# A recurrent attention kernel: squares written to the bank of their sum, a new order of some steps, and two banks for the attention product in the last steps

**Profile.** How to read it: one execution, slowest core, us unless ns; L and a number is a source line. 1 busy time by engine, 2 the same in 40 slices (tenths; PEclk the granted TensorE clock), 3 DMA queues, 4 the chain that set the end, 5 groups by cost and what they waited for, 6 DMA issues and landing times. The chain is left out here.

```text
span 1956.4 us, 27497 instructions
## 1 busy us (share of the span) xinstructions
PE 1867.9 (95%) x8024; PEld 1402.3 (72%) x8024; DVE 1395.5 (71%) x2425; ACT 1074.7 (55%) x2124; POOL 1089.2 (56%) x858
## 2 busy tenths in 40 slices
PE   5999999999999999999999999999999999999996
PEld 4766777777777777777777777777777777777774
DVE  5576767677777777777677867777676777777674
ACT  4555555555555555565555555555555556555642
POOL 3345555555655555555566555565555555555564
PEclk9999999999999999999999999999999999999998
DMA  6321111110211111021343111111111102121112
GB/s 222 119 88 64 54 54 60 38 64 27 80 32 64 48 43 59 30 77 38 124 141 104 58 50 58 39 59 54 54 59 38 64 27 80 32 65 48 54 60 81
DMA packets 69593, 127.66 MB, mean 65 GB/s; under 512 B 7504, under 2 KB 8096, under 8 KB 69536
## 3 DMA queue, kind: packets, MB, share of 16 engines
q1 hardware_dynamic: 68880, 125.33, 19.8%
q0 software_dynamic: 656, 1.64, 0.3%
HBM read 114.10 MB, written 12.85 MB: 65 GB/s over the span
## 5 line engine op out<-in xcount | busy, mean ns | idle before, releaser
L469 PE MATMUL pO<-wh,yq 128*128 128x512 f32 (+1 forms) x1032 | 349.5, 399 | 5.6 <-POOL yq L1378 5.6
L1373 POOL TENSOR_TENSOR yw<-yw,s 128x512 f32<-128x512 f32 x128 | 164.4, 1285 | 324.9 <-ACT yw L767 324.9
L1035 DVE TENSOR_TENSOR sq<-yw,sq 128x512 fp32r<-128x512 f32 x128 | 200.3, 1565 | 93.2 <-ACT sq L767 91.7
L1046 DVE SCALAR_TENSOR_TENSOR dec<-pS,scal,dec 128x128 f32<-128x128 f32 x512 | 144.0, 344 | 171.1 <-PE pS L469 127.5
L767 ACT ACTIVATE yw<-pY 128x512 f32<-128x512 f32 x128 | 76.9, 601 | 327.9 <-PE pY L469 305.8
L1378 POOL TENSOR_TENSOR yq<-yw,yq 128x512 fp32r<-128x512 f32 x128 | 171.0, 1336 | 133.9 <-ACT yq L767 133.9
L469 PE MATMUL pQ<-xh,wh 128*128 128x512 f32 x512 | 240.3, 469 | 0.0
L469 PEld LDWEIGHTS pO<-wh,yq 128*128 128x128 f32 (+1 forms) x1032 | 196.1, 190 | 52.1 <-issue 6.0
L1353 POOL TENSOR_SCALAR_AFFINE_SELECT dec<-gb 128x512 f32<-128x512 f32 x128 | 83.2, 650 | 244.6 <-issue 139.1
L1369 POOL TENSOR_TENSOR qe<-q,eg 128x512 f32<-128x512 f32 x128 | 214.5, 1676 | 5.4 <-POOL q L1359 5.4
L469 PE MATMUL pG<-xh,wh 128*128 128x512 f32 x512 | 215.8, 421 | 0.0
(11 more groups left out here) (185 smaller groups left out, 4088.5 us busy)
## 6 DMA issues: line engine op xcount, KB each, us to landing
raw<-wstream SPq DMA_DIRECT2D x224, 256.0 KB, 3.9
gb<-decay_rows SPq DMA_DIRECT2D x128, 256.0 KB, 3.5
acc<-x SPq DMA_DIRECT2D x16, 256.0 KB, 8.2
fg<-gate_layer SPq DMA_DIRECT2D x16, 256.0 KB, 3.1
fx<-x SPq DMA_DIRECT2D x16, 256.0 KB, 3.8
out<-fg SPq DMA_DIRECT2D x16, 256.0 KB, 2.1
x_hi<-xh SPq DMA_DIRECT2D x2, 1024.0 KB, 4.8
x_lo<-xl SPq DMA_DIRECT2D x2, 1024.0 KB, 7.4
```

The costliest lines, as they stand in the source:

```text
L469: return nc.tensor.matmul(o, l, r, start=start, stop=stop)
L1035: return tt(o, whole, hi.bitcast(F32), ALU.subtract)
L1046: last = stt(out=dec[:, c], in0=pS[:, c], scalar=scal_v[:, DT, s, h:h + 1], in1=dec[:, c], op0=ALU.mult, op1=ALU.mult)
L1373: tt(heads(yw[:, :]), heads(yw[:, :]), chunk_of(s_v, s), ALU.mult).then_inc(g_t, 1)
```

**Timings so far.**

| | before |
|---|---|
| time, median of 3 runs | 1958.32 us (1956.59 to 1961.05) |
| time of the profiled execution | 1958.16 us, span 1956.4 us |
| TensorE matmul busy | 1867.9 us, 95% of the span |
| VectorE busy | 1395.5 us, 71% |
| ScalarE busy | 1074.7 us, 55% |
| GpSimd busy | 1089.2 us, 56% |
| mean granted TensorE clock | 0.994 of full speed |
| DMA engines | 127.66 MB moved |

**Computes.**

```python
q, k = _apply_rope(hidden @ Wq.T, cos, sin), _apply_rope(hidden @ Wk.T, cos, sin)
v = hidden @ Wv.T
scores = jnp.einsum('bhnid,bhnjd->bhnij', qc, kc)
decay = jnp.where(causal, jnp.exp(G[..., :, None] - G[..., None, :]), 0.0)
y_intra = jnp.einsum('bhnij,bhnjd->bhnid', scores * decay, xc)
cstates = jnp.einsum('bhnjd,bhnje->bhnde', k_dec, xc)
...
_, prev = lax.scan(step, init, (chunk_decay, cstates))       # state = state * dec + cs
y_inter = jnp.einsum('bhnid,bhnde->bhnie', qc * jnp.exp(G)[..., None], prev)
y = y_intra + y_inter
rms = jnp.sqrt(jnp.mean(jnp.square(y), axis=-1, keepdims=True) + RMS_EPS)
y = y / rms * gnorm_w
gate = hidden @ Wg.T
y = y * (gate * jax.nn.sigmoid(gate))
s = y @ Wo.T
...
return x + s * g        # g: the silu of a dense layer with LoRA terms
```

**Patch.** ScalarE writes the squares of the attention product to the bank pZ instead of the SBUF tile yw; VectorE's subtraction that makes their low half reads them there. ScalarE's wait for the high and low halves of the gated tile before moves from the squares to the first write of yw behind them. In the steps of all groups, the transposes of the keys stand behind the query projection instead of before it, ScalarE's copy of the keys stands behind the high half of the gated tile, and VectorE makes the weighted values before the rope. In the last group of the last batch, steps 5 to 7 (`s > CU`) have an order of their own: the chunk state and the sum of squares stand ahead of the output product, ScalarE makes the squares ahead of the high half of the gated tile, GpSimd makes the mask ahead of the low half, and the attention product of steps 5 and 7 goes to the bank pG, so that it waits for the gated tile of two steps before and for the last clamp that read pG.

```diff
@@ -258,6 +258,10 @@
         def slot_of(k):
 
             return WO + NEXT.index(k)
+
+        def y_bank(s, last):
+
+            return pG if last and s > CU and s % 2 == 1 else pY
 
         def prologue_order():
 
@@ -535,11 +539,15 @@
                     last = nc.tensor.transpose(pK[:, cols], vT[:, cols], ident)
                 last.then_inc(pe_vt, 1)
 
-            def attention(t, s, k, u):
+            def attention(t, s, k, u, last_group):
+                pY = y_bank(s, last_group)
                 pe.wait_ge(v_sf, after(t))
                 if s % CU == 0:
                     pe.wait_ge(a_v, after(u))
-                pe.wait_ge(v_yg, after(t - 1))
+                if last_group and s > CU:
+                    pe.wait_ge(v_yg, after(t - 2)); pe.wait_ge(v_gc, after(t - (s - CU) - 1 + CU))
+                else:
+                    pe.wait_ge(v_yg, after(t - 1))
                 intra = mm(pY[:, :], chunk(v32, s), dec[:, :], True, s == 0)
                 if s == 0:
                     intra.then_inc(pe_y, 1)
@@ -594,18 +602,24 @@
                     late = first and s == 0
                     if not late:
                         scores(t, s, u)
-                    if ahead and h == 2:
-                        keys_transpose(un, usb)
                     if end and not last and s == CU:
                         pe.wait_ge(x_back[0], 32)
                     if j > 0 and isinstance(g, int) and g == 0 and s == 0:
                         pe.wait_ge(x_back[1], 32)
                     if ahead:
                         queries(t + CU, h, usb, weights(2 * h))
+                        if h == 2:
+                            keys_transpose(un, usb)
                         gates_begin(t + CU, h, usb, weights(2 * h + 1))
                     if late:
                         scores(t, s, u)
-                    attention(t, s, K + s, u)
+                    attention(t, s, K + s, u, last)
+                    if not ahead and s > CU:
+                        if s < KEPT:
+                            chunk_state(K + s, s, u)
+                        sum_squares(t)
+                        output(t - 1, None)
+                        continue
                     if ahead:
                         gates_end(h, usb)
                     if not late:
@@ -795,10 +809,9 @@
                              bias=ahead_v[:, NEG, cc, h:h + 1])
                 last.then_inc(a_dec, 1)
 
-            def y_square(t):
+            def y_square(t, pY):
                 act.wait_ge(pe_y, after(t))
-                act.wait_ge(a_yh, after(t - 1)); act.wait_ge(g_yl, after(t - 1))
-                f(yw[:, :], pY[:, :], ACT.Square).then_inc(a_y2, 1)
+                f(pZ[:, :], pY[:, :], ACT.Square).then_inc(a_y2, 1)
 
                 f(sh[:, :], pY[:, :], ACT.Square).then_inc(a_y2h, 1)
 
@@ -819,6 +832,7 @@
             def rms(t):
 
                 act.wait_ge(pe_ss, after(t))
+                act.wait_ge(a_yh, after(t - 1)); act.wait_ge(g_yl, after(t - 1))
                 f(yw[:, :], pZ[:, :], ACT.Ln, scale=1.0 / D, bias=eps_rms).then_inc(a_ln, 1)
                 act.wait_ge(a_ln, after(t))
                 f(yw[:, :], yw[:, :], ACT.Exp, scale=-0.5).then_inc(a_r, 1)
@@ -869,12 +883,14 @@
                             w_hi(G, N, m, k)
                     if nxt:
                         exp_cum(t + 1, s + 1, T)
+                    if ahead and h == 3:
+                        values_t(un)
+                    if last and s > CU:
+                        y_square(t, y_bank(s, last))
+                    if not (first and s == 0):
+                        y_hi(t - 1)
                     if ahead and h == 2:
                         keys(un, usb, K - 1 if s < CU else K + CU - 1)
-                    if ahead and h == 3:
-                        values_t(un)
-                    if not (first and s == 0):
-                        y_hi(t - 1)
                     if new and s > 0:
                         if s < 5:
                             act.wait_ge(pe_g, after(T + CU + s - 2))
@@ -886,7 +902,8 @@
                             act.wait_ge(pe_g, after(T + CU + 3))
                         for k, m in new:
                             w_hi(G, N, m, k)
-                    y_square(t)
+                    if not (last and s > CU):
+                        y_square(t, pY)
                     if nxt:
                         next_decay(t + 1, s + 1, G)
                     if s == 0:
@@ -1090,7 +1107,7 @@
                                op0=ALU.mult, op1=ALU.add)
                 last.then_inc(v_st, 1)
 
-            def gated(t):
+            def gated(t, pY):
                 dve.wait_ge(g_t, after(t))
                 stt(out=yw[:, :], in0=pY[:, :], scalar=gnc[:, 0:1], in1=yw[:, :], op0=ALU.mult, op1=ALU.mult
                     ).then_inc(v_yg, 1)
@@ -1141,14 +1158,14 @@
                         scalars(ahead, 0, j + 1 if end else j, 0 if end else g + 1, v_neg)
                     decayed_scores(t, s)
                     if not (first and s == 0):
-                        gated(t - 1)
+                        gated(t - 1, y_bank((s - 1) % CH, last and s > 0))
                     if s == 1:
                         for k, m in o_late:
                             w_lo(N + m, SLOT[m], k)
+                    if s < KEPT:
+                        weighted_values(K + s, s, U + s // CU)
                     if look:
                         rope(t + CU, usb)
-                    if s < KEPT:
-                        weighted_values(K + s, s, U + s // CU)
                     if s > 0:
                         for k, m in new:
                             w_lo(N + m, SLOT[m], k)
@@ -1160,7 +1177,7 @@
                             dve.wait_ge(fin_m, after(j * CH - 1))
                             nc.vector.memset(acc[:, (CH - 1) * 512:CH * 512], 0.0)
                     dve.wait_ge(a_y2, after(t)); dve.wait_ge(a_y2h, after(t))
-                    minus(sl[:, :], yw[:, :], sh[:, :]).then_inc(v_y2l, 1)
+                    minus(sl[:, :], pZ[:, :], sh[:, :]).then_inc(v_y2l, 1)
                     if look:
                         gate_clamp(t + CU)
                     if look and h == 1:
@@ -1171,7 +1188,7 @@
                         for k, m in new:
                             w_lo(N + m, SLOT[m], k)
                 if last:
-                    gated(T + CH - 1)
+                    gated(T + CH - 1, y_bank(CH - 1, last))
 
             nc.vector.memset(eps_ln, LN_EPS)
             nc.vector.memset(eps_rms, RMS_EPS).then_inc(p0_const, 1)
@@ -1401,9 +1418,11 @@
                         gated_rms(t - 1, (s - 1) % CH)
                     if not (last and s > CU):
                         silu(t + CU - 1, 1 if 0 < s <= CU else 0, (s - 1) % CU)
+                    if last and s > CU and nxt:
+                        mask(t + 1, s + 1, T)
                     if not (first and s == 0):
                         y_lo(t - 1)
-                    if nxt:
+                    if nxt and not (last and s > CU):
                         mask(t + 1, s + 1, T)
                     if look:
                         pool.wait_ge(pe_s, after(t - 1))
```

**Outcome.** The edit saved 2.5% of the run time.

| | before | after |
|---|---|---|
| time | 1958.77 us, median of 4 runs (1956.59 to 1961.05) | 1909.38 us, median of 4 runs (1909.23 to 1911.61) |
| ratio | | 0.9748, interval 0.9736 to 0.9761 |
| span of the profiled execution | 1956.4 us | 1907.4 us |
| idle time of TensorE (span less busy time) | 88.5 us | 52.6 us |
| VectorE busy | 1395.5 us | 1255.4 us |

A forecast was written before the change was run, and what follows sets the result against it. TensorE sets the time, busy 1868 of 1956 us. Gains of 25 (low half), 12 (keys) and 3.5 us (last steps) sum to 40.5 us off 1958.3, so 1918 us, range 1910 to 1935.

The forecast's parts named there:

- TensorE's two kinds of waits in the body: Sums of squares wait 27.5 us in 33 places for VectorE's low half; key transposes 12.3 us in 32 for GpSimd's sum.
- The subtraction becomes 1.1 us shorter: VectorE's low half of the squares, reading a bank instead of an SBUF tile: about 0.7 us instead of 1.77 us.
- The earlier weighted values fill 0.45 us: Weighted values, moved ahead of the rope, fill the 0.45 us in which VectorE waits for the queries.
- The removed stalls are worth their listed idle time, 25 + 12 us: TensorE in the body: 25 us gained from waits for the low half, 12 us from waits for the key sum.
- the wait that was expected to stay (about 2 us): Low-half wait, about 2 us, staying where a batch's last group multiplies an output tile as well.
- the keys' part, 12 us: Key transposes, now behind twelve projection matmuls and long after the key sum, no longer wait: 12 us gained.
- The last steps gain 3.5 us: Three attention products skip 2.15 us waits for the gated tile; counted 0.7 us a step, 1.5 us for the last chain.
- The way to a slower kernel: ScalarE's late key copy delays weight halves and squares; TensorE waits 0.8 us more in 32 steps: about 1984 us; slower 0.03.

**Why the prediction was right in direction and wrong in size.**

The main cause: **the subtraction that makes the low half of the squares reads one of its operands from a PSUM bank and takes 0.69 us instead of 1.57 us in the mean.** With that alone the kernel took 1909.6 us against 1956.2 us, 46.5 us of the 49 that the change gains. With the squares in another SBUF tile instead and the waits moved alike it took 1957.7 us against 1957.8 us. The two new orders, of the weighted values and of the keys' transposes, end the same waits by another way and gained 30.6 and 28.3 us alone; the two together without the bank were not run, so the bank is shown to be enough, and not to be needed.

- *TensorE's two kinds of waits in the body are what the change removes.* Right: TensorE's wait for the low half fell from 27.5 to 5.4 us, of which 4.5 us are new waits in the last three steps, and its wait for the keys from 12.3 to 1.1 us.
- *The subtraction becomes 1.1 us shorter where GpSimd works beside it.* Right, and for the reason given: 1.77 us became 0.68 us. It was read from VectorE's clamp, which reads a bank and took 0.68 us while GpSimd multiplied. The Trainium skill, "SBUF — State Buffer", "Who interferes with whom", says that a VectorE instruction with two SBUF inputs contends with a GpSimd instruction that reads SBUF, and one with at most one such input, outside its two-port modes, does not. The trace agrees: with two, the 125 subtractions that started while GpSimd worked took 1.43 to 1.79 us and the three others 0.68 to 0.69 us; with one, all took 0.68 to 0.69 us.
- *The earlier weighted values fill 0.45 us in which VectorE waits.* Right, but a larger effect was put at nothing: the three weight halves behind them then do more of their work before GpSimd starts its own, and took 2.33 us instead of 3.45 us. With this order alone the kernel took 1925.5 us against 1956.2 us.
- *The removed stalls are worth their listed idle time, 25 + 12 us.* Wrong, the term that was mis-sized most. A stall for the low half listed as 0.76 us cost 1.00 us from matmul to matmul: idle time is counted from the modelled end of a matmul (0.40 us), while the next follows after 0.24 us. By step, the stall for the low half cost 1.0 us in two steps of a group and the transposes of the keys cost 0.5 us in two, not 0.83 and 0.38 us. With some extra in the first and last groups of the batches, where the wait that was expected to stay (about 2 us) went too, the body gained 51.5 us up to the last steps, not 37.
- *The later transposes give the keys' part, 12 us.* Right as a mechanism, wrong as a share. The squares in the bank alone also ended the wait for the keys (1.1 us left), because VectorE's key rope, which GpSimd's key sum needs, stands behind the subtraction. The later transposes alone gained 28.3 us, the earlier weighted values alone 30.6 us: each opens slack before the same waits. The parts were added up as if each owned its wait.
- *The last steps gain 3.5 us: 0.7 us a step and 1.5 us at the end.* Wrong in sign: they cost 2.5 us. The step that failed is that the attention product would start well before, once the wait for the gated tile was gone. It did so only in the first of the three steps, 2.41 us after the scores instead of 3.17 us. In the other two, with the output product last, VectorE's accumulation and state come right ahead of the decayed scores, and attention started 3.02 and 3.01 us after the scores. Squares and subtraction, no longer covered by the output product, cost waits of 1.20, 1.21 and 2.06 us. From the last step's scores to the end the new order took 25.8 us and the old one 26.1 us, 0.3 us less and not 1.5 us. That these waits make up the loss is read from the timelines; no run takes them out one by one. With the old last steps and the rest of the change, the stretch from the sixth step's scores in the last group to the end took 46.5 us instead of 48.9 us (46.4 us in the kernel before). With TensorE's old order alone put back there, the kernel took 1914.9 us against the change's 1909.4 us: what the new orders of ScalarE and GpSimd make late, TensorE's new order hides.
- *The way to a slower kernel: ScalarE's late copy of the keys holds up what is behind it.* It did not happen: with the keys' order changed alone the kernel took 1927.8 us against 1956.2 us.

The errors partly cancelled: 14.5 us too little in the body, 6 us too much in the last steps.

**What to carry to other kernels.**

Where VectorE takes the difference of two SBUF tiles while GpSimd works, look whether one of them can lie in a PSUM bank that is free just then; here that was the bank which the sum of the same numbers would overwrite a little later. Measure what a stall costs from start to start of the instructions around it, against a like step without it, and don't add up the gains of changes that end the same waits; run one alone. In a short chain of dependent steps, moving one operation on one engine changes what stands in line on the others: look at each engine's next instruction, not only at the wait that goes.

**What the runs showed of the hardware that had not been expected.**

The price of contention went to either engine. In the fourth step of a group, GpSimd's add, which had started before the subtraction, took 1.30 us with either place of the squares. The subtraction took 1.45 us from SBUF and 0.69 us from the bank, and GpSimd's product, which started during the longer subtraction, 1.53 and 1.29 us. So the bank helped both: with it alone GpSimd was 37.5 us less busy (1089.2 to 1051.7 us), in the full change 54 us, without a change to its work in the body.

Where three weight halves with two SBUF inputs stood ahead, GpSimd's product started beside the last of them and took 1.74 us before and 1.75 us with the bank alone. It fell to 1.30 us in the full change, where the earlier weighted values had let those halves end before it started.

ScalarE was no slower in writing the squares to a bank: 0.58 us, against 0.60 us to SBUF.
